# Replicated loads of a state-space scan as one DMA each, with the partitions in another order

**Profile.** One profiled execution on the slowest core, in us unless ns is written; L12 is line 12 of the kernel. 1 busy time (PEld: TensorE's weight loads), 2 busy tenths in 40 slices (PEclk: granted clock), 3 DMA queues, 4 the chain that ended last, 5 costly groups with the idle time before them and its releaser, 6 DMA issues.

```text
span 3971.3 us, 70138 instructions
## 1 busy us (share of the span) xinstructions
PE 3274.3 (82%) x16548; PEld 2120.0 (53%) x16548; DVE 3654.0 (92%) x2281; ACT 2562.4 (65%) x4811; POOL 3266.8 (82%) x1722
## 2 busy tenths in 40 slices
PE   7676888788888888888888888888888888878886
PEld 4354555555555555555555555555555555555554
DVE  6787999999999999999999999999998999989997
ACT  3255666667666666666666666767666667666665
POOL 0027988898888889988998899889998989888896
PEclk9898999999999999999999999999999999999998
DMA  9966666665667566565767666566766655576666
GB/s 324 343 89 153 158 157 153 166 157 136 148 153 183 151 152 157 146 157 141 164 155 175 155 153 155 135 161 157 163 158 169 154 151 142 143 171 152 158 158 155
DMA packets 382793, 646.12 MB, mean 163 GB/s; under 512 B 86845, under 2 KB 258881, under 8 KB 382081
## 3 DMA queue, kind: packets, MB, share of 16 engines
q1 hardware_dynamic: 289458, 538.92, 49.5%
q0 software_dynamic: 67776, 85.24, 14.0%
q10 hardware_dynamic: 25104, 16.91, 1.8%
HBM read 515.55 MB, written 142.80 MB: 166 GB/s over the span
## 4 chain that ended last, share of the span: by engine, by line
issue 29%; POOL 24%; PE 11%; SPq 10%; DVE 10%; DMA 8%; ACT 7%; POOLq 1%; DVEq 1%; ACTq 0%
POOL u L1028 15%; SPq L340 6%; PE bank L641 6%; POOL out_rows L987 5%; DVE h L1227 4%; DVE hc L1216 4%; DMA dt<-dt_rows 3%; SPq L328 3%; POOL xg L975 3%; ACT bank L800 2%; DMA w_sb<-w 2%; DMA dt<-x 1%; ACT ht L842 1%; PE bank L496 1%; PE bank L650 1%
## 5 line engine op out<-in xcount | busy, mean ns | idle before, releaser
L1028 POOL TENSOR_TENSOR u<-dtx,b_sb 128x1024 f32<-128x1024 f32 x1024 | 2490.3, 2491 | 229.0 <-DVE h L1227 204.4
L1227 DVE TENSOR_TENSOR_SCAN h<-bank,u 128x1024 f32<-128x1024 f32 x1024 | 2302.3, 2277 | 49.1 <-ACT bank L800 34.9
L800 ACT ACTIVATE bank<-dt,a_neg 128x1024 f32<-128x1024 f32 x1026 | 1129.0, 1108 | 553.6 <-DVE h L1227 263.2
L641 PE MATMUL bank<-xgt,w_sb 128*128 128x256 f32 x4096 | 1088.8, 412 | 335.7 <-ACT ht L842 159.2
L1216 DVE TENSOR_TENSOR hc<-h,bank 128x2048 f32<-128x2048 f32 x514 | 1164.9, 2266 | 166.7 <-ACT bank L870 165.9
L641 PEld LDWEIGHTS bank<-xgt,w_sb 128*128 128x128 f32 x4096 | 782.4, 201 | 731.9 <-issue 635.9
L650 PE MATMUL bank<-w_sb,ht 128*128 128x256 f32 x4096 | 939.0, 382 | 58.8 <-ACT o_sb L857 42.5
L650 PEld LDWEIGHTS bank<-w_sb,ht 128*128 128x128 f32 x4096 | 762.9, 191 | 253.8 <-issue 158.5
L842 ACT ACTIVATE ht<-bank,b_sb 128x256 f32<-128x256 f32 x1024 | 423.3, 463 | 314.4 <-PE bank L641 279.5
L600 PE MATMUL bank<-hc,rsum 128*32 128x512 f32 x4112 | 551.6, 609 | 3.8 <-DVE hc L1216 3.8
L987 POOL DMA_INDIRECT out_rows<-o_sb,sidx x258 | 415.4, 1610 | 126.4 <-issue 65.5
(11 more groups left out here) (114 smaller groups left out, 1813.1 us busy)
## 6 DMA issues: line engine op xcount, KB each, us to landing
b_sb<-bc_rows SPq DMA_DIRECT2D x1032, 128.0 KB
c_sb<-bc_rows SPq DMA_DIRECT2D x1032, 128.0 KB
dt<-dt_rows SPq DMA_DIRECT2D x528, 128.0 KB
dtx<-dtx_rows SPq DMA_DIRECT2D x528, 128.0 KB, 2.9
w_sb<-w SPq DMA_DIRECT2D x18, 1024.0 KB
dt_rows<-dt_n SPq DMA_DIRECT2D x137, 128.0 KB, 2.4
dtx_rows<-dtx_n SPq DMA_DIRECT2D x137, 128.0 KB
out_rows<-y_sb POOLq DMA_DIRECT2D x34, 512.0 KB
```

The costliest lines, as they stand in the source:

```text
L641: mm = pe.matmul(m_ps[:, c, :], w1_sb[:, kk, ch * P:(ch + 1) * P], xgt[:, kk, :], start=(kk == 0), stop=(kk == KD - 1))
L800: act.activation(a_ps[k % 2], dt[:, k % GPP, :], ACT.Exp, scale=a_neg[:, col:col + 1]).then_inc(a_ready, 1)
L1028: pool.tensor_tensor(u[:, k % UB, :], dtx[:, gp, :], b_sb[:, j, :], ALU.mult).then_inc(u_ready, 1)
L1227: dve.tensor_tensor_scan(h[:, k, :], a_ps[k % 2], u[:, k % UB, :], 0.0, ALU.mult, ALU.add).then_inc(scan_done, 1)
```

**Timings so far.**

| what | value |
|---|---|
| launch, median of three | 3977.1 us |
| profiled execution | 3972.99 us, span 3971.3 us |
| VectorE (DVE) busy | 3654.0 us, 92% |
| GpSimd (POOL) busy | 3266.8 us, 82% |
| TensorE (PE) busy | 3274.3 us, 82% |
| ScalarE (ACT) busy | 2562.4 us, 65% |
| DMA | 646.12 MB, mean 163 GB/s |
| SyncE's queue q1 | 289458 packets, 538.92 MB, 49.5% of 16 engines' span |
| issue of `w_sb<-w`, 1024 KB, one DMA (L317) | median 398 ns |
| `dtx<-dtx_rows`, 128 KB, issue to landing | median 2.9 us |
| `xnt<-xn_transposed`, 512 KB in one DMA, issue to landing | median 3.6 us |

**Computes.**

```python
dt = softplus(einsum('bsd,ed->bse', xn, dt_w) + dt_b)
A = -exp(log_A)                       # [256 channels, 32 states]
b = einsum('bsd,nd->bsn', xn, B_w) + B_b
c = einsum('bsd,nd->bsn', xn, C_w) + C_b
def step(h, inp):                     # over the 1024 tokens
    A_bar = exp(A[None] * dt_t[..., None])
    h = A_bar * h + (dt_t * x_t)[..., None] * b_t[:, None, :]
    y = einsum('bdn,bn->bd', h, c_t) + D_skip * x_t
```

**Change tried.** Partition p held state p // 32 and channel p % 32; it now holds channel p // 4 and state p % 4. The host's layout of `log_a` and of the summing matrix `rsum` follows. A replicated load becomes one DMA: for `b` and `c` the outer 32 rows repeat the same 4 source rows, for `dt` and `dtx` each of 32 source rows is repeated 4 times. The counts that the waits compare with lose their factor `R`. On SyncE's queue the load of `w1` moves ahead of the second and third dt load.

```diff
             def load_bc(dst, sem_in, row, jj):
 
                 first = jj // (2 * NG) % 4 * 2 * N + row + jj % NG * R
-                for r in range(R):
-                    src = bc_d[bass.ds(first + r, 1), :].rearrange("a t -> (a t)").partition_broadcast(RD)
-                    sp.dma_start(dst[r * RD:(r + 1) * RD, :], src).then_inc(sem_in, 16)
+                src = bc_d[bass.ds(first, R), :].unsqueeze(0).to_broadcast([RD, R, S])
+                sp.dma_start(dst, src).then_inc(sem_in, 16)
...
             def load_group(dst, src_d, sem_in, par, gh, gp):
 
                 src = src_d[(par * NQ + gh * GPP + gp) * RD:(par * NQ + gh * GPP + gp + 1) * RD, :]
-                for r in range(R):
-                    sp.dma_start(dst[r * RD:(r + 1) * RD, gp, :], src).then_inc(sem_in, 16)
+                sp.dma_start(dst[:, gp, :], src.unsqueeze(1).to_broadcast([RD, R, S])).then_inc(sem_in, 16)
...
                     next_b(1)
-                    if last:
-                        next_dt(1)
-                        next_dt(2)
                     if s == SPE - 1:
                         sp.wait_ge(fill_done, st * FS + FD)
                         settle(sp)
                         sp.wait_ge(w1_in, 16 * (e + 1))
                         settle(sp)
                         load_w1((e + 1) % E)
+                    if last:
+                        next_dt(1)
+                        next_dt(2)
                     next_c(0)
...
                         if gp == 0:
-                            pool.wait_ge(b_in[j], 16 * R * (st + 1))
+                            pool.wait_ge(b_in[j], 16 * (st + 1))
...
-    log_a = g["L0_attn_log_A"].reshape(D // (P // r), P // r, N // r, r).transpose(3, 1, 2, 0)
+    log_a = g["L0_attn_log_A"].reshape(D // (P // r), P // r, N // r, r).transpose(1, 3, 2, 0)
...
-        "rsum_d": np.tile(np.eye(P // r, dtype=np.float32), (r, 1)),
+        "rsum_d": np.repeat(np.eye(P // r, dtype=np.float32), r, axis=0),
```

More of the change, by code:

```diff
@@ L481, in _ @@
             for i in range(2):
-                sp.wait_ge(b_in[i], 16 * R * (STEPS + 1))
-                sp.wait_ge(c_in[i], 16 * R * (STEPS + 1))
+                sp.wait_ge(b_in[i], 16 * (STEPS + 1))
+                sp.wait_ge(c_in[i], 16 * (STEPS + 1))
             for gp in range(GPP):
-                sp.wait_ge(dt_in[gp], 16 * R * (2 * B + 1))
-                sp.wait_ge(dtx_in[gp], 16 * R * (2 * B + 1))
+                sp.wait_ge(dt_in[gp], 16 * (2 * B + 1))
+                sp.wait_ge(dtx_in[gp], 16 * (2 * B + 1))
             sp.wait_ge(b_st, 16 * (NG + 2 + STEPS) + 1)
@@ L818, in _ @@
             for k in range(2):
-                act.wait_ge(dt_in[k], 16 * R)
+                act.wait_ge(dt_in[k], 16)
                 decay(k, k)
             slots_in(1)
-            act.wait_ge(c_in[1], 16 * R)
+            act.wait_ge(c_in[1], 16)
             act.activation(c_ps, c_sb[:, 1, 0:HALF], ACT.Copy).then_inc(c_ready, 1)
@@ L862, in c_copy @@
                         if i == 0:
-                            act.wait_ge(c_in[1], 16 * R * (st + 2))
+                            act.wait_ge(c_in[1], 16 * (st + 2))
                             act.wait_ge(dt_done, p + 2)
@@ L866, in c_copy @@
                             if i == 2:
-                                act.wait_ge(c_in[0], 16 * R * (st + 1))
+                                act.wait_ge(c_in[0], 16 * (st + 1))
                             act.wait_ge(hc_done, 4 * st + i + 1)
@@ L903, in _ @@
                         if tng == 0 and tk < GPP:
-                            act.wait_ge(dt_in[tk], 16 * R * (2 * b + ts // HPB + 1))
+                            act.wait_ge(dt_in[tk], 16 * (2 * b + ts // HPB + 1))
                         act.wait_ge(scan_done, st * NG + k + 1 + SCAN0)
@@ L1023, in _ @@
                         if gp == 0:
-                            pool.wait_ge(b_in[j], 16 * R * (st + 1))
+                            pool.wait_ge(b_in[j], 16 * (st + 1))
                         if ng == 0 and k < GPP:
-                            pool.wait_ge(dtx_in[gp], 16 * R * (hf + 1))
+                            pool.wait_ge(dtx_in[gp], 16 * (hf + 1))
                         pool.wait_ge(scan_done, st * NG + k - UB + 1 + SCAN0)
```

**Effect.** The edit saved 3.9% of the run time.

The changed kernel takes 3820.38 us (median of four runs, 3817.81 to 3824.14) against 3977.11 us; the ratio is 0.9607, with a 95% interval of 0.9594 to 0.962. The profiled execution took 3817.81 us, its span is 3816.1 us. First the page after: the span, the busy times, the DMA packets, the line of SyncE's queue q1 (packets, MB, share of the span of 16 engines), and the two chains' shares.

What follows compares the result with a forecast made beforehand. The prediction took VectorE's chain, interrupted by late dt loads at half boundaries, to set the pace. 3.5 us in 32 halves gives 112 us, the w1 move zero: 3977 - 112 = 3865 us, range 3790 to 3960.

Steps and rivals of the forecast that it cites:

- a late dt load interrupts VectorE at the half boundary: Loop: late dt loads interrupt VectorE's pace-setting chain, about 190 us idle in all, most of it at the half boundary.
- GpSimd's products that free the dt buffers: Half boundary: GpSimd had finished the product freeing the dt buffers about 6 us before the queue came to them.
- the queue's issue time is on that path: SyncE's queue at the boundary: one issue saves 1.5 us per load; VectorE feels 3.5 us in 32 halves, 112 us.
- the DMA engines keep their rate: End of the boundary wait: engines already 1.05 busy at 262 GB/s, bytes unchanged, so earlier issue turns partly into queueing.
- moving w1 is worth nothing: At 8 boundaries: w1 ahead delays two dt loads by up to 4 us, ends TensorE's wait earlier; put at zero.
- a source repeated inside each row moves more slowly: Boundary loads: 1 us more per load costs some 3 us per half, 4070 us; chance of slower overall 0.11.

**Why the prediction was right, and the step of it that was wrong.**

**The main cause.** A replicated load of 512 KB has to pass two places, SyncE's queue and the 16 DMA engines, and at each of the 32 half boundaries some ten transfers come close together; the last dt loads then hold up the decays, and with them VectorE. The change made both places faster: the queue from 1.86 to 0.65 us per load, the DMA engines from about 233 to about 407 GB/s, 2.25 to 1.29 us per load (each measured at the start of the loop, where all loads are free to go; in the 6 us after the second dt load of a boundary it is 238 GB/s before and 332 after, mean of 32). VectorE's idle time in the loop fell from 232 to 84 us, and that is the gain. The table has the kernels by the slower of the two places:

| kernel | queue, us per load | DMA engines, us per load | ratio to before |
|---|---|---|---|
| changed | 0.65 | 1.29 | 0.961 |
| changed, 21 semaphore increments ahead of each load | 1.81 | not full | 0.986 |
| changed, each load as two DMAs of 64 partitions | 1.27 | 2.02 (260 GB/s) | 0.998 |
| before: four DMAs of 32 partitions side by side | 1.86 | 2.25 | 1 |
| changed, 32 increments | 2.45 | not full | 1.036 |
| four DMAs, each spread over all partitions | 2.55 | not full | 1.020 |

The time follows the slower place, but for the last two rows: with 32 increments a load goes out whole only at the end of its 2.45 us, while the four pieces flow throughout theirs; that reason is argued from the order of the issues and wasn't tried by itself. Faster engines with the queue's old pace brought 1.4% (3916.99 us); a faster queue (1.27 us) with DMA engines still near their old rate brought 0.2% (3962.86 us); both together brought 3.9%. Neither is the cause alone.

Where VectorE stood idle shows what each of the two does. The second column is the whole run, span less busy time. The next two are windows counted from the first dtx load of a boundary and summed over 31 boundaries (the last one runs into the end of the loop); the wait for the second dt load falls into the first of them.

| kernel | VectorE idle, us | 20 to 30 us after | 30 to 60 us after | ACT's waits for dt, us |
|---|---|---|---|---|
| before | 317.3 | 108.8 | 83.5 | 253.8 |
| changed, 21 increments | 264.1 | 103.3 | 40.5 | 252.0 |
| changed, two DMAs of 64 partitions | 322.4 | 103.6 | 97.7 | 226.9 |
| changed | 168.3 | 9.9 | 44.9 | 48.5 |

The gap behind the second dt load closes only when both places are fast. What faster engines save by themselves, 53 us, lies mostly behind it, 30 to 60 us after the first dtx load.

**That a late dt load interrupts VectorE at the half boundary: right.** ACT's waits for dt fell from 253.8 to 48.5 us and VectorE's waits for the c copies behind them from 165.9 to 44.3 us. VectorE had about 190 us idle in the loop by the estimate from two halves; by the windows of the whole loop it was 232 us before (3660 less 3428 us), and 84 us after (3505 less 3421 us), which is the 155 us by which the span shrank, but for 7 us. Most of it does stand at the boundary: 108.8 and 83.5 us in the two windows of the table. One reading was off without harm: it is not GpSimd's products that free the dt buffers but ScalarE's decays, and at a boundary where the second dt load began at 2020.03 us, the decays that free its buffer had ended by 2012.6 us.

**That the queue's issue time is on that path: right, but only together with the rate.** The queue's part was put at 1.5 us per load with an issue of 0.4 us; it became 1.2 us, as such a load takes 0.54 to 0.64 us to issue. The second dt load was to land 3 to 5 us earlier. At one boundary of each kernel it went out 6.1 us earlier relative to the first dtx load, and it had landed at least 4.6 us earlier (its decay started 25.7 us after the first dtx load before, held up by the load, and 21.1 us after it now, held up by VectorE). VectorE was to feel 3.5 us of it in each half; where that wait falls it felt (108.8 - 9.9) / 31 = 3.2 us. Had only the queue changed, little would have been gained: with two DMAs of 64 partitions per load the queue saved 0.6 us per load, and the kernel took 3962.86 us.

**That the DMA engines keep their rate: wrong, and a term of the sum is missing by it.** The prediction took from unchanged bytes that the engines, full at 262 GB/s in the last microseconds of the wait, would move them no faster, and that earlier issue would partly become queueing. Queueing did come: a dt load landed in a median of 7.6 us after its issue, and in 5.0 us with 21 increments ahead of each load. But the rate rose, as said above, since each DMA now writes all 128 partitions. The sum had 3.5 us per half, 112 us; the gain was 157 us, 4.9 us per half. The part at the second dt load was sized well. What the sum left out is the idle time behind it: 30 to 60 us after the first dtx load VectorE was idle for 83.5 us before and 44.9 us after, and with faster engines and the queue's old pace for 40.5 us. That the forecast came near is partly luck: in the kernel that comes closest to its picture, a faster queue (though by 0.6 us per load, not 1.5) with DMA engines near their old rate, the gap behind the second dt load kept 103.6 of its 108.8 us and the gain was 9 us, not 112.

What sets the rate is how far a DMA's partitions spread: four DMAs per load spread over all partitions kept the engines busy for 1738 us in the run, one DMA per load 1671 us, but four of 32 neighbouring partitions 1966 us and two of 64 neighbouring partitions 2024 us. (By this whole-run figure the two DMAs of 64 are no faster than the four of 32; by the windows at the start of the loop they are, 257 to 263 against 225 to 238 GB/s. The runs do not say why.) The Trainium skill says it of the ports by which DMAs reach the SBUF, the on-chip memory ("SBUF — State Buffer", section "Door 1: The DMA port swizzle"): partitions 0 to 31 and 0 to 63 both reach 8 of 16 ports, and 0 to 127 reach all 16. The runs agree in the order: 233 and 260 GB/s for pieces of 32 and 64 partitions, 407 GB/s for 128. Which port is the busy one no trace shows.

**That moving w1 is worth nothing: right.** With w1 put back behind the two dt loads and the rest of the change kept the kernel took 3819.75 us, against 3820.38 us. ACT then waits 24.5 us less for dt, and TensorE at most 24.2 us more for w1.

**The danger that a source repeated inside each row moves more slowly: it did not come.** A whole load of b, 512 KB, landed in a median of 4.1 us after its issue, and the loads of dt and dtx, whose source rows are the repeated ones, share in the higher rate at the boundaries. The danger lay in another shape. In the old partition order, one DMA per load has 4 outer rows in its source, and that kernel took 5154.31 us in its one run: the mean share of the DMA engines was 0.27 while loads were queued. The Trainium skill gives the rule ("DMA: Bandwidth & Descriptors", section "Why a DMA increments its semaphore by 16 and not by 1"): a DMA runs on the largest number of engines up to 16 that divides the outermost sizes of both its sides, here 4. The trace agrees, with 12 small packets fewer per load than the change, whose DMAs have 16 each.

**What to carry to other kernels.**

Before pieces of a load are merged for the sake of the queue, compare both times per load, the queue's from two neighbouring issues that wait for nothing and the DMA engines' from a window in which their share is 1; look at the slower one first, and expect little from speeding up the other alone (0.2% here). Spread a DMA over all 128 partitions, and look at the outer size of its source: with 32 outer rows the loads went at 397 to 416 GB/s, with 4 outer rows at 101 to 104 GB/s. Where a replicated layout stands in the way, change the order of the partitions, which here cost only the host's layout of a few constants. Equal bytes do not mean equal DMA time: read GB/s beside the share.

**What the runs showed that was not expected.**

- A DMA that writes every fourth partition costs SyncE 0.63 us to issue, one of 32 neighbouring partitions 0.45 us; a load over 128 partitions costs 0.54 to 0.65 us. Why is open.
- At a share of about 1.05 the DMA engines moved 233 GB/s in 32-partition pieces, and at 1.03 they moved 416 GB/s in 128-partition loads.
- A semaphore increment on SyncE's queue takes about 56 ns (32 of them lengthen the distance between loads from 0.65 to 2.45 us).
- The waits of ScalarE for dt are no measure of the time by themselves: they were the same (253.8 and 252.0 us) in two kernels that are 1.4% apart. The idle time of VectorE, which sets the pace, is: 317.3 and 264.1 us.
